# Moving the turn-back, the residual and the normalisation to other steps of the gate stage's loop

## The chip, the cores and the metric

The kernel runs on one NeuronCore of a Trainium2 chip. Its time is device microseconds of one execution; the number to compare is the median over runs. Each engine (TensorE or PE, VectorE or DVE, ScalarE or ACT, GpSimd or POOL, and SyncE or SP, which here only issues transfers) runs its own queue in order and is held only by the semaphores written into the program. PEld stands for TensorE's weight loads, which overlap its matmuls.

## The reference

A graph layer and a routed feed-forward layer over 12500 nodes with 256 features:

```
x = x + gnn(layernorm(x))        # edge messages summed per node, two linear layers, batch norm + relu
xf = layernorm(x)                # x is the residual x2 of the kernel
H = gelu(xf @ W1 + b1)           # 256 -> 1024
probs = softmax(H @ Wg + bg)     # 8 experts
assign = argmax(probs)
out = x + probs[e] * (H @ Wd[e] + bd[e])   for e = assign
```

## The kernel before

The program runs five stages one behind the other: it sorts the edges and sends messages, collects them per node, applies the two linear layers (lin), computes the gate (gate), and runs the experts (exp). The change lies in the stage gate, which takes the span from about 2122 to 2702 us.

gate works through 25 chunks of 512 nodes, numbered i, of which each has KC = 8 steps k; a step is one block of 128 of the 1024 hidden units. The order is written out by hand for each engine, in a function chunk(i, s, before) that all_chunks() calls, and s is the buffer half (i modulo 2). In a step, TensorE forms the product for block k in six matmuls (L2162; each factor is split into a high and a low part), transposes block k - 1 of the activations back (back(), L2109), and adds to the gate logits what block k - 2 gives (add_logits(), L2118 and L2119). ScalarE applies Gelu twice (L1913 into act_h, L1914 into the rounded act_hi) and copies the transposed block into the payload (keep_back(), L1899). VectorE forms act_lo, the remainder act_h - act_hi (keep_rest(), L2005).

Beside this, each chunk must be prepared ahead of its own steps:

- ScalarE writes the second layer's output with batch norm and relu, out2 (second_output(), L1882, two halves).
- TensorE turns it back to rows of nodes in PSUM ps_x (turn_back(), L2091, 8 transposes).
- VectorE adds the input x to it: the residual x2 (residual(), L1961). SyncE then loads the next x, as the buffer for x is single.
- VectorE takes mean and variance (moments(): four bn_stats and four bn_aggr, L1966, L1971), guesses the reciprocal root (guess()) and betters it three times (closer(): three small linked instructions each, L1983 to L1985), and writes the normalised rows xn (normalise(), L1991, four instructions).
- TensorE turns xn (turn_xn(), L2100, 8 transposes, again into ps_x); ScalarE and VectorE take its high part and remainder (keep_xnT(), L1889; keep_xnT_rest(), L1998). The first product of the chunk waits for the latter.

out2 and xn share one SBUF buffer (turns), and both transposes share the one ps_x, so these steps form a ring: second_output waits for the turn_xn before it, turn_back waits for keep_xnT_rest before it.

Before, in chunk i: normalise(i + 1) stands at k = 2 on VectorE, turn_xn(i + 1) at k = XN_AT = 4 on TensorE, second_output(i + 2) at k = 5 and 6 on ScalarE, turn_back(i + 2) and residual(i + 2) at k = 7.

For the chunk before, i - 1, VectorE picks the expert (choose(), k = 1), TensorE counts (count(), k = 3), VectorE finds the row of each token (find_places(), k = 3), and GpSimd scatters the payload rows with four indirect transfers (send(), L1858). GpSimd also copies x2 into the payload (L1869).

## Time and profile before

| | us |
|---|---|
| median of 3 runs | 3152.27 (3146.28 to 3158.3) |
| the profiled execution's own time | 3152.27 |
| its span, first to last instruction | 3150.5 |
| PE busy | 2823.8 (90%) |
| DVE busy | 2431.8 (77%) |
| ACT busy | 1641.5 (52%) |
| POOL busy | 793.1 (25%) |

The busy shares are means over five stages with different limits. How the stage gate stands has to be read from views limited to it: the windows view (busy time of each engine in a stretch), the waits (who waited for whom) and the timeline (instructions in order of time; a row gives start, duration, engine, line, what is written and read, how many were merged, and in brackets the idle time just before it and what ended it). In merged rows of PE the modelled ends overlap the next instruction, so the pace is read from the starts.

### The profile page before, as it was taken

What the parts mean: (1) busy time and instruction counts of PE and PEld (TensorE: products, weight loads), DVE (VectorE), ACT (ScalarE), POOL (GpSimd) and SP (SyncE); (2) the same over time, 40 slices, a digit from 0 to 9 for tenths busy, and PEclk for the clock granted to TensorE, in tenths of its full rate; (3) what the DMA queues carried; (4) which work ended last, traced back from release to release, by engine and by line L of the source; (5) the groups of instructions that cost most, each with busy time, mean ns of one, the idle gap of its engine ahead of it and who ended that gap; (6) DMA issues with size and microseconds to landing.
All of it is one profiled execution on the core that took longest, in us unless ns stands there. A gap on an engine that the chain in (4) does not pass through costs nothing. (4 is left out here: it accounts for less than half of the span.)

```text
span 3150.5 us, 70238 instructions
## 1 busy us (share of the span) xinstructions
PE 2823.8 (90%) x20200; PEld 2366.4 (75%) x20201; DVE 2431.8 (77%) x5978; ACT 1641.5 (52%) x3211; POOL 793.1 (25%) x733
## 2 busy tenths in 40 slices
PE   4676769999999969999999999888999999499998
PEld 2333359999898968888888887656777777399998
DVE  8887889988888858888888887776666666666665
ACT  3665148777777732222222223676777777633332
POOL 1000017777777730000000000121222222122222
PEclk9898889999999989999999999998999999699999
DMA  2332029999999989999899995002444444566664
GB/s 44 120 107 83 7 75 369 362 349 354 354 355 354 354 308 331 333 333 338 327 334 327 330 329 198 0 7 75 147 169 167 166 156 158 210 215 213 211 212 143
DMA packets 214808, 710.53 MB, mean 226 GB/s; under 512 B 28496, under 2 KB 104314, under 8 KB 189515
## 3 DMA queue, kind: packets, MB, share of 16 engines
q1 hardware_dynamic: 130778, 405.55, 37.9%
q0 software_dynamic: 83952, 304.02, 25.0%
q8 instruction: 40, 0.66, 0.1%
q14 instruction: 38, 0.30, 0.0%
HBM read 383.91 MB, written 340.05 MB: 230 GB/s over the span
## 5 line engine op out<-in xcount | busy, mean ns | idle before, releaser
L1409 PE MATMUL coll_ps_sum<-coll_rows,coll_hot 128*128 128x256 f32 x2940 | 658.4, 381 | 29.6 <-DVE coll_hot L1344 29.0
L1409 PEld LDWEIGHTS coll_ps_sum<-coll_rows,coll_hot 128*128 128x128 f32 x2940 | 549.7, 190 | 109.2 <-DVE coll_hot L1344 36.4
L915 POOL DMA_INDIRECT messages<-send_msg,send_to x448 | 525.0, 1172 | 166.1 <-issue 141.4
L1060 PE MATMUL send_ps_msg<-send_parts,send_pick 128*128 128x256 f32 x3584 | 538.8, 293 | 1.2
L1100 ACT ACTIVATE send_msg<-send_ps_msg 128x1024 f32<-128x1024 f32 x448 | 459.6, 1026 | 140.3 <-PE send_ps_msg L1060 138.9
L1060 PEld LDWEIGHTS send_ps_msg<-send_parts,send_pick 128*128 128x128 f32 x3584 | 456.1, 190 | 12.6 <-issue 4.9
L1344 DVE TENSOR_SCALAR coll_hot<-coll_nodes,coll_rows 128x128 f32<-128x128 f32 x1470 | 393.5, 341 | 2.9 <-DMA coll_rows<-messages 1.7
L963 DVE TENSOR_SCALAR send_pick<-send_ps_local,edges_down 128x512 fp32r<-128x512 f32 x448 | 334.6, 747 | 8.3 <-PE send_ps_local L1048 1.5
L1463 ACT ACTIVATE nodes_hid<-coll_ps_turned 128x256 f32 (+1 forms) x98 | 37.7, 384 | 551.4 <-PE coll_ps_turned L1241 551.4
L2005 DVE TENSOR_TENSOR gate_act_lo<-gate_act_h,gate_act_hi 128x512 fp32r<-128x512 f32 x200 | 141.8, 709 | 167.4 <-ACT gate_act_hi L1914 149.3
L1538 POOL CAST lin_x_hi<-lin_hT 128x1024 fp32r<-128x1024 f32 x25 | 29.1, 1162 | 948.6 <-ACT lin_hT L1674 895.5
L2462 PE MATMUL exp_ps_y<-exp_w_hi,exp_hT_hi 128*128 x840 | 244.5, 291 | 6.9 <-DVE exp_hT_lo L2416 6.9
L2353 ACT ACTIVATE exp_hT_hi<-exp_ps_t 128x1024 fp32r<-128x1024 f32 x105 | 107.8, 1027 | 260.5 <-PE exp_ps_t L2451 259.9
L2462 PE MATMUL exp_ps_y<-exp_w_lo,exp_hT_hi 128*128 x840 | 236.1, 281 | 0.0
L2462 PE MATMUL exp_ps_y<-exp_w_hi,exp_hT_lo 128*128 x840 | 235.9, 281 | 0.0
L1913 ACT ACTIVATE gate_act_h<-gate_ps_h,gating_b 128x512 f32<-128x512 f32 x200 | 138.5, 692 | 129.7 <-PE gate_ps_h L2162 127.7
L1455 ACT ACTIVATE coll_high<-coll_rows 128x256 fp32r<-128x256 f32 x392 | 166.6, 496 | 60.5 <-DMA coll_rows<-messages 57.5
L591 DVE TENSOR_REDUCE sort_place<-sort_banks 128x8 f32<-128x784 f32 x224 | 185.6, 866 | 10.3 <-PE sort_banks L766 9.3
L1048 PE MATMUL send_ps_local<-send_localT,edges_spread 128*128 128x128 f16 x1792 | 179.0, 223 | 7.8 <-DVE send_pick L963 4.8
L2326 POOL DMA_INDIRECT out_dram<-exp_res,exp_token x105 | 103.3, 984 | 326.9 <-DVE exp_res L2435 322.3
L1858 POOL DMA_INDIRECT regions<-gate_pay,gate_where_i x96 | 94.3, 982 | 328.4 <-DVEq L2041 306.4
L762 PE MATMUL sort_banks<-sort_offset,edges_spread 128*128 128x396 f16 x448 | 116.3, 345 | 66.3 <-DVE sort_place L591 61.2
(324 smaller groups left out, 5852.2 us busy)
## 6 DMA issues: line engine op xcount, KB each, us to landing
coll_rows<-messages SPq DMA_DIRECT2D x98, 1300.0 KB, 7.6
coll_rows<-messages SPq DMA_DIRECT2D x98, 1170.0 KB, 7.6
exp_pay<-regions SPq DMA_DIRECT2D x105, 646.0 KB
send_window<-node_rows SPq DMA_DIRECT2D x112, 128.0 KB, 6.0
node_rows<-sort_xn SPq DMA_DIRECT2D x25, 512.0 KB, 5.1
coll_own<-node_rows SPq DMA_DIRECT2D x98, 128.0 KB, 4.2
sort_xt<-in_x_dram SPq DMA_DIRECT2D x24, 512.0 KB, 4.4
layers_w<-in_x_dram SPq DMA_DIRECT2D x24, 384.0 KB
```

The source lines that it names most:

```text
L591: dve.tensor_reduce(place[:, n % BATCH, 2 * a0:2 * a1].rearrange("p (a u) -> p a u", u=2), ranks[:, a0:a1, 0:2 * NB].rearrange("p a (b u) ...
L915: pool.indirect_dma_start(out=runs_out[:, :], out_offset=bass.IndirectOffsetOnAxis(ap=to[:, s, q:q + 1], axis=0), in_=msg[:, s, q, :, :].r ...
L963: dve.tensor_scalar(pick[:, q * RUN:(q + 1) * RUN, :], ps_local[:, q % 2], k.down[:, 0:1], None, ALU.is_equal).then_inc(pick_ready, 1)
L1048: ins = pe.matmul(ps_local[:, q % 2, a, :], k.spread[:, q * RUN + a, :], localT[:, d, :], start=True, stop=True)
L1060: ins = pe.matmul(ps_msg[:, q % 2, a, :], pick[:, q * RUN + a, :], parts[:, s % 2, part, :], start=(part == 0), stop=(part == 1))
L1100: act.activation(msg[:, s, q, :, 0:D], ps_msg[:, q % 2, :, :], ACT.Copy).then_inc(kept, 1)
L1344: ins = dve.tensor_scalar(hot_of(s, j), nodes[:], node_of(u, j), weight_of(u, j), ALU.is_equal, ALU.mult)
L1409: ins = pe.matmul(ps_sum[:, s, 0:D], hot_of(s, j), features(u, j), start=(j == CX), stop=(j == CJ - 1))
L1455: ins = act.activation(high[:, s, j, :], features(u, j), ACT.Copy, scale=weight_of(u, j))
L1913: act.activation(act_h[:, k % 2, :], ps_h[:, k % 2, :], ACT.Gelu, bias=b_sb[:, k:k + 1]).then_inc(h_ready, 1)
L2005: dve.tensor_tensor(act_lo[:, k % 2, :], act_h[:, k % 2, :], act_hi[:, k % 2, :].bitcast(F32), ALU.subtract).then_inc(act_lo_ready, 1)
L2462: ins = pe.matmul(ps_y[:, s, 0:D], h[:, s, k, :], w[:, ds(e, 1), k, :].rearrange("p o f -> p (o f)"), start=(k == 0 and h is hT_hi and w i ...
```

## The change

TensorE's queue, the stretch of steps k = 4 and 5 in the loop. Here gate_ps_b is written by back(), gate_ps_x by turn_xn, gate_ps_h by the product and gate_ps_g by the logits. Before:

```order
L2109 MATMUL gate_ps_b<-all_ident,gate_act_h 128x128 x4
L2096 REGISTER_ALU
L2100 MATMUL gate_ps_x<-all_ident,gate_turns 128x128 x8
L2162 MATMUL gate_ps_h<-gate_xnT_hi,gate_w_hi 128x512
L2162 MATMUL gate_ps_h<-gate_xnT_lo,gate_w_hi 128x512
L2162 MATMUL gate_ps_h<-gate_xnT_hi,gate_w_lo 128x512
L2118 MATMUL gate_ps_g<-gate_act_hi,gate_wg_parts 16x512
L2119 MATMUL gate_ps_g<-gate_act_lo,gate_wg_parts 16x512
```

The same place after the change (lines are one or two higher; the first row is again back() of k = 3):

```order
L2110 MATMUL gate_ps_b<-all_ident,gate_act_h 128x128 x4
L2163 MATMUL gate_ps_h<-gate_xnT_hi,gate_w_hi 128x512
L2163 MATMUL gate_ps_h<-gate_xnT_lo,gate_w_hi 128x512
L2163 MATMUL gate_ps_h<-gate_xnT_hi,gate_w_lo 128x512
L2119 MATMUL gate_ps_g<-gate_act_hi,gate_wg_parts 16x512
L2120 MATMUL gate_ps_g<-gate_act_lo,gate_wg_parts 16x512
L2163 MATMUL gate_ps_h<-gate_xnT_hi,gate_w_hi 128x512
L2163 MATMUL gate_ps_h<-gate_xnT_lo,gate_w_hi 128x512
L2163 MATMUL gate_ps_h<-gate_xnT_hi,gate_w_lo 128x512
L2106 REGISTER_ALU
L2110 MATMUL gate_ps_b<-all_ident,gate_act_h 128x128 x4
L2101 MATMUL gate_ps_x<-all_ident,gate_turns 128x128 x8
```

The eight transposes of xn have moved behind the product of k = 5 and back() of k = 4.

VectorE's queue, from the remainder of the step in which normalise stands. Before, this is k = 2, and the step behind it begins with the last row:

```order
L2005 TENSOR_TENSOR gate_act_lo<-gate_act_h,gate_act_hi 128x512
L1983 SCALAR_TENSOR_TENSOR gate_half<-gate_rstd 128x4
L1984 TENSOR_TENSOR gate_half<-gate_half,gate_var 128x4
L1985 SCALAR_TENSOR_TENSOR gate_rstd<-gate_half,gate_rstd 128x4
L1983 SCALAR_TENSOR_TENSOR gate_half<-gate_rstd 128x4
L1984 TENSOR_TENSOR gate_half<-gate_half,gate_var 128x4
L1985 SCALAR_TENSOR_TENSOR gate_rstd<-gate_half,gate_rstd 128x4
L1989 REGISTER_ALU
L1991 TENSOR_SCALAR gate_turns<-gating_x,gate_mv,gate_rstd 128x256 x4
L2003 REGISTER_ALU
L2005 TENSOR_TENSOR gate_act_lo<-gate_act_h,gate_act_hi 128x512
L2030 TENSOR_TENSOR gate_place<-gate_ps_p,gate_first 128x32
```

After, the same instructions stand at k = 4, and the next remainder is followed by keep_xnT_rest:

```order
L2006 TENSOR_TENSOR gate_act_lo<-gate_act_h,gate_act_hi 128x512
L1984 SCALAR_TENSOR_TENSOR gate_half<-gate_rstd 128x4
L1985 TENSOR_TENSOR gate_half<-gate_half,gate_var 128x4
L1986 SCALAR_TENSOR_TENSOR gate_rstd<-gate_half,gate_rstd 128x4
L1984 SCALAR_TENSOR_TENSOR gate_half<-gate_rstd 128x4
L1985 TENSOR_TENSOR gate_half<-gate_half,gate_var 128x4
L1986 SCALAR_TENSOR_TENSOR gate_rstd<-gate_half,gate_rstd 128x4
L1990 REGISTER_ALU
L1992 TENSOR_SCALAR gate_turns<-gating_x,gate_mv,gate_rstd 128x256 x4
L2004 REGISTER_ALU
L2006 TENSOR_TENSOR gate_act_lo<-gate_act_h,gate_act_hi 128x512
L1999 TENSOR_TENSOR gate_xnT_lo<-gate_ps_x,gate_xnT_hi 128x1024
```

Normalise has moved two steps, turn_xn one.

The rest of the change, by engine: on VectorE, residual(i + 1) and half of the moments stand at k = 0, the other half with guess() at k = 2, one closer() at k = 3 behind find_places; on TensorE, turn_back(i + 1) stands at the end of k = 0, behind the last logits of the chunk before; on ScalarE, keep_xnT is at k = 5 and second_output(i + 2) at k = 6 and 7; on GpSimd, send(i - 1) stands ahead of the copy of x2 instead of behind it. The turn_back(1) and residual(1, 1) ahead of the loop fall away. Nothing is computed that was not computed before.

```diff
--- before.py
+++ after.py
@@ -78,7 +78,7 @@
 
 TURN_LOGITS_AT = 1
 COUNT_AT = 3
-XN_AT = 4
+XN_AT = 5
 
 
 def ds(start, size):
@@ -1862,13 +1862,14 @@
                         ).then_inc(sent[s], 16)
 
                 def chunk(i, s, before):
+                    if later(i):
+                        send(i - 1, 1 - s)
+
                     if later(i, 2):
                         pool.wait_ge(sent[s], 16 * CH * before)
                     pool.wait_ge(residual_ready, i + 1)
                     pool.sem_inc(pool_turn, 1)
                     pool.tensor_copy(pay[:, s, :, PAY_X:PAY_X + D], x2[:, s]).then_inc(x2_copied, 1)
-                    if later(i):
-                        send(i - 1, 1 - s)
 
                 all_chunks(pool, chunk)
 
@@ -1920,8 +1921,8 @@
                             keep_back(i - 1, 1 - s, KC - 1, None)
                         if k == 0 and later(i):
                             keep_logits(i - 1)
-                        if XN_AT < k <= XN_AT + DH and comes(i, 2):
-                            second_output(i + 2, k - XN_AT - 1)
+                        if k >= KC - DH and comes(i, 2):
+                            second_output(i + 2, k - (KC - DH))
 
                 for k in range(DH):
                     second_output(0, k)
@@ -2045,20 +2046,21 @@
                     for k in range(KC):
                         keep_rest(i, k)
                         if k == 0 and not is_last(i):
-                            moments(i + 1, 1 - s, 0, CH)
-                            guess()
+                            residual(i + 1, 1 - s)
+                            moments(i + 1, 1 - s, 0, CH // 2)
                         if k == 1 and later(i):
                             choose(i - 1, 1 - s)
-                        if k == 1 and not is_last(i):
+                        if k == 2 and not is_last(i):
+                            moments(i + 1, 1 - s, CH // 2, CH)
+                            guess()
+                        if k == 3 and later(i):
+                            find_places(i - 1, 1 - s)
+                        if k == 3 and not is_last(i):
                             closer()
-                        if k == 2 and not is_last(i):
+                        if k == 4 and not is_last(i):
                             closer()
                             closer()
                             normalise(i + 1, 1 - s)
-                        if k == 3 and later(i):
-                            find_places(i - 1, 1 - s)
-                        if k == KC - 1 and comes(i, 2):
-                            residual(i + 2, s)
                         if k == XN_AT and not is_last(i):
                             keep_xnT_rest(i + 1, 1 - s)
 
@@ -2070,7 +2072,6 @@
                     closer()
                 normalise(0, 0)
                 keep_xnT_rest(0, 0)
-                residual(1, 1)
                 all_chunks(dve, chunk)
                 steps.restart()
                 choose(LAST, 0)
@@ -2175,12 +2176,11 @@
                             turn_xn(i + 1)
                         if k == 0 and later(i):
                             add_logits(i - 1, KC - 1)
-                        if k == KC - 1 and comes(i, 2):
-                            turn_back(i + 2)
+                        if k == 0 and not is_last(i):
+                            turn_back(i + 1)
 
                 turn_back(0)
                 turn_xn(0)
-                turn_back(1)
                 pe.wait_ge(split, 1)
                 all_chunks(pe, chunk)
                 back(LAST, KC - 1)
```

## Rows read from the trace of the kernel before

**Rows 1.** Windows view: us, busy per engine (PE PEld DVE ACT POOL), clock, DMA.

```profile
2350.00:2440.00 90.00, 89.59 (x543) 68.29 (x542) 60.87 (x198) 67.74 (x114) 19.78 (x20) 1.00 0.45 164
```

**Rows 2.** Waits of PEld, 2160 to 2650: us in total, times, longest.

```profile
PEld gate_ps_x L2100 <- DVE gate_turns L1991: 7.7, 20, 0.9
PEld gate_ps_x L2091 <- ACT gate_turns L1882: 4.5, 22, 0.2
```

**Rows 3.** Timeline of PEld, one chunk: start, duration, engine, line.

```profile
2341.17 0.19 PEld L2162 LDWEIGHTS gate_ps_h<-gate_xnT_hi,gate_w_hi 128*128 128x128 f32 x1
...
2353.68 0.58 PEld L2109 LDWEIGHTS gate_ps_b<-all_ident,gate_act_h 128*128 128x128 f32 x4
2354.53 0.86 PEld L2100 LDWEIGHTS gate_ps_x<-all_ident,gate_turns 128*128 128x128 f32 x8 [0.27 <-DVE gate_turns L1991]
2355.36 0.19 PEld L2162 LDWEIGHTS gate_ps_h<-gate_xnT_hi,gate_w_hi 128*128 128x128 f32 x1
...
2357.11 0.58 PEld L2109 LDWEIGHTS gate_ps_b<-all_ident,gate_act_h 128*128 128x128 f32 x4
...
2363.30 0.19 PEld L2162 LDWEIGHTS gate_ps_h<-gate_xnT_hi,gate_w_hi 128*128 128x128 f32 x1
```

**Rows 4.** Timeline of ScalarE in the same chunk: k = 4, then k = 5.

```profile
2354.20 0.69 ACT L1913 ACTIVATE gate_act_h<-gate_ps_h,gating_b 128x512 f32<-128x512 f32 x1 [0.98 <-PE gate_ps_h L2162]
2354.78 0.68 ACT L1914 ACTIVATE gate_act_hi<-gate_ps_h,gating_b 128x512 fp32r<-128x512 f32 x1
...
2358.21 0.68 ACT L1914 ACTIVATE gate_act_hi<-gate_ps_h,gating_b 128x512 fp32r<-128x512 f32 x1
```

**Rows 5.** Timeline of VectorE in the same chunk, k = 0 to 5.

```profile
2345.54 1.39 DVE L1966 BATCH_NORM_STATS2 gate_stats<-gating_x 128x6 f32<-128x256 f32 x4
...
2347.79 0.17 DVE L1980 TENSOR_SCALAR gate_rstd<-gate_rstd 128x4 int32<-128x4 int32 x1
...
2350.32 0.16 DVE L2025 TENSOR_SCALAR gate_token<-gate_token 128x4 f32<-128x4 f32 x1
...
2351.31 0.69 DVE L2005 TENSOR_TENSOR gate_act_lo<-gate_act_h,gate_act_hi 128x512 fp32r<-128x512 f32 x1 [0.23 <-DVE gate_rstd L1985]
...
2353.10 1.38 DVE L1991 TENSOR_SCALAR gate_turns<-gating_x,gate_mv,gate_rstd 128x256 f32<-128x256 f32 x4
2354.39 0.69 DVE L2005 TENSOR_TENSOR gate_act_lo<-gate_act_h,gate_act_hi 128x512 fp32r<-128x512 f32 x1
...
2356.36 0.69 DVE L2005 TENSOR_TENSOR gate_act_lo<-gate_act_h,gate_act_hi 128x512 fp32r<-128x512 f32 x1 [0.33 <-DVE gate_first L2040]
...
2359.04 0.69 DVE L2005 TENSOR_TENSOR gate_act_lo<-gate_act_h,gate_act_hi 128x512 fp32r<-128x512 f32 x1 [0.85 <-ACT gate_act_hi L1914]
```

**Rows 6.** The residual's line: count, duration in ns min/median/max, first and last start.

```profile
L1961 DVE TENSOR_TENSOR gating_x<-layers_w,gate_ps_x x25: 1212/1215/1220, 2127.5 to 2652.8; 128x1024 f32<-128x1024 f32 x25
```

**Rows 7.** Timeline of GpSimd, first two of the four scatters.

```profile
2356.98 0.97 POOL L1858 DMA_INDIRECT regions<-gate_pay,gate_where_i  x1 [11.91 <-DVEq L2041]
2358.26 0.95 POOL L1858 DMA_INDIRECT regions<-gate_pay,gate_where_i  x1 [0.30 <-issue]
```

**Rows 8.** Timeline of TensorE at the start of the stage gate.

```profile
2139.08 1.94 PE L2091 MATMUL gate_ps_x<-all_ident,gate_turns 128*128 128x128 f32 x8 [2.58 <-ACT gate_turns L1882]
2140.68 0.78 PE L2162 MATMUL gate_ps_h<-gate_xnT_hi,gate_w_hi 128*128 128x512 f32 x1
2141.25 0.63 PE L2162 MATMUL gate_ps_h<-gate_xnT_lo,gate_w_hi 128*128 128x512 f32 x1
...
2144.59 0.39 PE L2162 MATMUL gate_ps_h<-gate_xnT_hi,gate_w_hi 128*128 128x512 f32 x1
2144.83 0.39 PE L2162 MATMUL gate_ps_h<-gate_xnT_lo,gate_w_hi 128*128 128x512 f32 x1
```

**Rows 9.** Timeline of TensorE in the sort stage, matmuls behind an idle time.

```profile
182.52 0.84 PE L762 MATMUL sort_banks<-sort_offset,edges_spread 128*128 128x396 f16 x2 [3.52 <-DVE sort_place L591]
...
206.81 0.51 PE L762 MATMUL sort_banks<-sort_offset,edges_spread 128*128 128x396 f16 x2 [1.67 <-DVE sort_place L591]
...
215.69 0.60 PE L762 MATMUL sort_banks<-sort_offset,edges_spread 128*128 128x396 f16 x2 [1.66 <-DVE sort_place L591]
216.09 0.87 PE L766 MATMUL sort_banks<-sort_hot,edges_rank 128*128 128x396 bf16 x2
```

## The prediction, made before the changed kernel was run

> **What bounds the kernel now.** I read first the windows view of the stage that the change edits, gate. In 2350 to 2440 us TensorE is busy 89.59 of 90 us at a granted clock of 1.00, while VectorE has work for 60.87 and ScalarE for 67.74 [rows 1]. So this stage ends when TensorE's queue ends, and a change inside it is worth what it does to TensorE's idle time. Then the waits of TensorE's weight loads (the loads show a gap that the pipelined matmuls hide): from 2160 to 2650 us they waited 7.7 us in 20 places for the normalised rows (L1991) and 4.5 us in 22 places for the second output (L1882) [rows 2]. That is 0.35 and 0.2 us in a chunk whose period, from one k = 0 to the next, is 2363.30 - 2341.17 = 22.13 us [rows 3]. All that a better order could win is therefore about 0.55 us in each of some 24 chunks, 13 us or 0.4% of the kernel. What it could lose has no such ceiling, so I then followed one chunk through the timeline, engine by engine, to see how long the normalised rows need from their first cause, and how far TensorE gets in that time.
>
> **The change, part by part.** No arithmetic is added or removed: in each chunk the same 8 + 8 transposes, the same activations and the same VectorE steps stand at other places. (VectorE's statistics are only cut in two.)
>
> 1. *turn_back and the residual, from k = 7 to the next chunk's k = 0.* Its 8 transposes hold TensorE's queue as long at either place (0.86 us for turn_xn's 8 [rows 3]). Before, they waited 0.2 us, since they followed ScalarE's second output closely [rows 2]. Now that output is written at k = 6 and 7, and TensorE comes to it one set of matmuls, one back() and one pair of logit matmuls later, over 2 us. That wait goes: -0.2 us a chunk. In exchange TensorE now comes to the logits of k = 7 one turn_back sooner; I allow 0.1 us a chunk for a wait there on VectorE's act_lo, which no row shows (0 and 0.4 are the ends: it is there in time, or late by half of the 0.86 us taken away).
>
> 2. *Normalise from k = 2 to k = 4, turn_xn from k = 4 to k = 5.* This is the term that decides. The rows go two steps later on VectorE, their reader only one step later on TensorE. Before, the start of the chain was the remainder of k = 2 and TensorE still had back(1), all of k = 3 with the count, k = 4 and back(3) to do. Now the chain starts at k = 4's remainder, and TensorE has only back(3), k = 5 and back(4) to do.
>  The supply: ScalarE takes k = 4's product as soon as TensorE has finished it, at 2354.20 after 0.98 us of idling, and has act_hi ready at 2354.78 + 0.68 = 2355.46 [rows 4]. VectorE starts such a remainder 0.15 us after (2359.04 against 2358.21 + 0.68 [rows 4, 5]). From the start of the remainder through two closer() and the four tensor_scalar to the end was 2351.31 to 2353.10 + 1.38 = 2354.48, 3.17 us [rows 5], and TensorE's load started 0.05 us after that, at 2354.53 [rows 3]. All of this now stands at k = 4: 2355.46 + 0.15 + 3.17 + 0.05 = 2358.83.
>  The reader: back(3) ends at 2353.68 + 0.58 = 2354.26. Without turn_xn there, k = 5 follows at once, and k = 5 with back(4) took 2357.11 + 0.58 - 2355.36 = 2.33 us [rows 3]. TensorE arrives at turn_xn at 2356.59. It waits 2358.83 - 2356.59 = 2.24 us.
>  Is VectorE free when act_hi of k = 4 comes? It had ended choose() at 2350.32 + 0.16 = 2350.48 [rows 5] and, with no closer() behind it, can take the remainder of k = 2 at 2350.6. Then 0.69 for it, 0.70 for half of the four bn_stats (1.39) and 1.03 for the aggregate and guess (2345.54 to 2347.96 is 2.42, less 1.39) [rows 5] lead to 2353.0. After a linked step 0.23 us pass before the next remainder (the idle time at 2351.31), so that of k = 3 starts at 2353.25; with find_places it takes 2356.36 - 0.33 - 2354.39 = 1.64 us [rows 5], one closer() 0.6 (three steps of 0.16 and their links), and 0.23 again: 2355.7, some 0.1 to 0.2 us after act_hi is there. The wait becomes 2.4 us. Its ends are 2.2 (VectorE in time) and 2.9 (the residual of 1.2 us [rows 6], now at k = 0, makes k = 1 late and nothing in between catches up).
>  The old wait of 0.35 us goes with the old place. Since the chain starts from TensorE's own k = 4, the wait is not a one-off that gives TensorE a lead or the others a reserve: it comes again in each chunk that has a successor, 24 times.
>
> 3. *The second output from k = 5 and 6 to k = 6 and 7* is 2 x 0.8 us of ScalarE in the same chunk. It makes the first activation of the next chunk late by up to 0.8 us. ScalarE waits for TensorE before most of its steps in this chunk, as the 0.98 us at 2354.20 [rows 4], and is level again by k = 2. Nothing on TensorE's path waits for k = 0's product for over 2 us. I cost it at nothing; with the cover gone it would be the 2.9 above.
>
> 4. *GpSimd: send before copy.* The scatters started at 2356.98, behind find_places, and are four of about 1.3 us [rows 7]. The copy of x2 now comes behind them, near the next chunk's k = 6, and its reader is the residual at the following k = 0, some 7 us on. Queued behind it is nothing before the next find_places. SyncE's queue is as it was; its next load of x still has one chunk from a residual to the next. Nothing.
>
> 5. *The prologue.* turn_back(1) leaves it. It started at 2139.08 and TensorE's first product behind it at 2140.68 [rows 8]. The remainder that this product waits for is one that turn_back(1) had to wait for too, so it was there by 2139.08: -1.6 us, once (at most the 2.58 us of waiting more).
>
> 6. *The granted clock.* The stage ran at 1.00 with no idle time of 1 us in it. Now it gets one of about 2.4 us in each chunk. What an idle time does is to be seen in the sort stage: behind one of 1.67 us the pairs of matmuls took 0.51 as before, behind another of 1.66 us the second took 0.87, behind one of 3.52 us 0.84 at once [rows 9]. Of 13 such idle times of 1.4 to 1.8 us between 160 and 305 us 5 were followed by the low level (1.2 GHz), and both of over 3 us. What a fall costs: at the start of gate 8 matmuls took 2144.59 - 2141.25 = 3.34 us at 1.2 GHz, and take 0.23 us each at 2.4 GHz, so 1.5 us are lost [rows 8]. The loss lies in TensorE's queue between one wait and the next and is not covered. From 0 of 24 to 24 of 24 falls that is 0 to 36 us; I take the share of the nearest rows, 10 of 24, 15 us.
>  The Trainium skill (TensorE: Matmul & The Clock Gate, "HAM oscillation — how this bites in real kernels") tells of a kernel in which every K-tile waited for its data and every one began at the low clock. By that rule all 24 waits would be paid for, and the sum would be 21 us more than mine. The trace agrees in that both idle times over 3 us were followed by 1.2 GHz, and differs for the shorter ones.
>
> **The sum.** Per chunk 2.4 - 0.35 - 0.2 + 0.1 = 1.95 us, x 24 = 46.8; less 1.6 for the prologue: 45.2; and 15 for the clock: +60 us. The profiled execution took 3152.27 us (its span 3150.5), which is also the median of the three runs. 3152.3 + 60 = 3212 us, 1.9% slower.
>
> **Rivals.**
> - *The stall without any fall of the clock.* The eight falls of thirteen that did not come speak for it, and that TensorE is dense before and behind the wait. 3152.3 + 45.2 = 3197 us.
> - *A fall in every chunk* (the rule above), or VectorE late in addition. For it: 2.4 us is longer than the idle times behind which 5 in 13 fell, and at over 3 us all did. 3152.3 + 45.2 + 36 = 3233 us; with the 2.9 us end 3245.
> - *A wait of half the size* (the chain shorter, because the steps between run closer together when VectorE is not behind). 1.2 us x 24 less 0.45 x 24 and 1.6 leaves +16: 3168 us. Against it: the 3.17 us are the sum of linked steps that were back to back already.
> - *Faster.* The normalised rows are there before TensorE comes to them at k = 5. It decides from the point where the time from k = 4's product to the end of normalise (4.6 us by rows 4 and 5) is below what TensorE has queued there, 0.58 + 2.33 = 2.9 us. Then both old waits go and nothing comes: -0.55 x 24 - 1.6 = -15 us, 3137 us. It would need ScalarE to have k = 4 a whole step sooner, and it cannot have it before TensorE computes it.
> - *The change doesn't do what it says.* The order of the instructions on TensorE and VectorE shows the moves, so this is left at nothing.
>
> **How the numbers follow.** Stall with some falls 0.5 (own range 3200 to 3226), without 0.2, with all or VectorE late 0.16, half the wait 0.08, faster 0.06. A measurement of this kernel can tell about 0.5% (16 us) from no change. Faster by over that: 0.04; within: 0.06 (half of the smallest stalls, and the weak end of the faster case); slower: 0.90. The range that leaves out half a wait and less, and an addition of several late steps, is 3182 to 3245 us.
>
> **What would show it.** In the profile of the changed kernel: TensorE's loads of turn_xn wait for VectorE's normalise (L1992 there) some 24 times by 2.2 to 2.9 us, 55 us in all; the wait for the second output is gone; the chunk's period is 24 us or more instead of 22.13; ScalarE waits for turn_xn by 3 us or so before its xnT_hi; the clock of the stage is under 1.00 where I am right on the falls. I am wrong if the wait at turn_xn is under 1 us, or if a new wait of TensorE stands at the logits, at k = 0's matmuls or at turn_back instead.

## The result: 1.75% slower, by one wait in each chunk

| | us |
|---|---|
| before, median of 4 runs | 3153.26 (3146.28 to 3158.3) |
| changed, median of 4 runs | 3207.71 (3205.88 to 3209.09) |
| ratio, with its 95% interval | 1.0175 (1.0164 to 1.0187) |
| the changed kernel's profiled execution | 3201.47 |

The forecast was 3212 us, between 3182 and 3245. What follows is read from the profiled execution, which was some 6 us shorter than the timed ones.

First the same stretch as in [rows 1], and the stage as a whole, in the windows view of the changed kernel (columns as there: us, busy time and instructions of PE, PEld, DVE, ACT and POOL, granted clock, share of the DMA engines, GB/s):

```profile
2350.00:2440.00 90.00, 82.99 (x493) 63.53 (x492) 53.83 (x164) 62.09 (x105) 15.91 (x17) 0.98 0.41 151
2188.00:2640.00 452.00, 409.89 (x2483) 314.37 (x2482) 280.59 (x897) 306.82 (x516) 88.16 (x91) 0.99 0.39 144
```

TensorE was busy for 89.59 of 90 us; now it stands idle for 7 of 90, and no other engine has become the bound: VectorE and ScalarE have less work in the stretch than before, since fewer steps fit into it. The waits of the weight loads say where the 7 us are, answering to [rows 2] (2160 to 2700 us; us in total, times, longest):

```profile
PEld gate_ps_x L2101 <- DVE gate_turns L1992: 56.3, 22, 2.6
```

This is the one row that matters (each of the others is 3.7 us or less in total, and at most 0.3 us at a time): turn_xn waits for normalise 2.56 us each time, where it waited 0.35. The row for the second output (L1882 before) has gone. The two engines that take the turned rows now wait as well, ScalarE for TensorE and VectorE for ScalarE; they wait because TensorE was late and add nothing:

```profile
ACT gate_xnT_hi L1890 <- PE gate_ps_x L2101: 55.0, 22, 2.5
DVE gate_xnT_lo L1999 <- ACT gate_xnT_hi L1890: 38.6, 22, 1.8
```

Now one chunk in order of time, VectorE, ScalarE, GpSimd and the weight loads from k = 4 on (start, duration, engine, line; in brackets the idle time and what ended it). It answers to [rows 3 to 5]:

```profile
2368.18 0.69 ACT L1914 ACTIVATE gate_act_h<-gate_ps_h,gating_b 128x512 f32<-128x512 f32 x1 [0.98 <-PE gate_ps_h L2163]
2368.76 0.68 ACT L1915 ACTIVATE gate_act_hi<-gate_ps_h,gating_b 128x512 fp32r<-128x512 f32 x1
2369.76 0.74 DVE L2006 TENSOR_TENSOR gate_act_lo<-gate_act_h,gate_act_hi 128x512 fp32r<-128x512 f32 x1 [0.23 <-DVE gate_rstd L1986]
2369.95 0.59 PEld L2110 LDWEIGHTS gate_ps_b<-all_ident,gate_act_h 128*128 128x128 f32 x4
2371.60 1.46 DVE L1992 TENSOR_SCALAR gate_turns<-gating_x,gate_mv,gate_rstd 128x256 f32<-128x256 f32 x4
2373.11 0.86 PEld L2101 LDWEIGHTS gate_ps_x<-all_ident,gate_turns 128*128 128x128 f32 x8 [2.57 <-DVE gate_turns L1992]
2374.52 1.05 POOL L1872 COPY gate_pay<-gating_x 128x1024 f32<-128x1024 f32 x1
```

ScalarE starts on k = 4's product at 2368.18 and has act_hi at 2369.44. VectorE comes to the remainder 0.32 us later, runs remainder, two closer() and normalise until 2373.06, and TensorE's load starts 0.05 us after. That is 4.93 us from ScalarE's start. TensorE's last load before it (back() of k = 4) ended at 2370.54, 2.36 us from ScalarE's start. The difference, 2.57 us, is the wait, and every length in it hangs on k = 4 of the same chunk. The period, from one turn_xn to the next, was 22.1 to 22.3 us in most chunks before and is 24.11 to 24.29 in 18 of the 23 periods behind the first; in the other five it is 25.64 to 25.84.

Those five are falls of the granted clock. In TensorE's timeline one of them looks so:

```profile
2274.47 1.09 PE L2101 MATMUL gate_ps_x<-all_ident,gate_turns 128*128 128x128 f32 x8 [2.34 <-DVE gate_turns L1992]
2275.88 0.63 PE L2163 MATMUL gate_ps_h<-gate_xnT_hi,gate_w_lo 128*128 128x512 f32 x1
2276.30 0.63 PE L2119 MATMUL gate_ps_g<-gate_act_hi,gate_wg_parts 128*16 128x512 f32 x1
...
2278.01 0.63 PE L2163 MATMUL gate_ps_h<-gate_xnT_hi,gate_w_lo 128*128 128x512 f32 x1
2278.44 1.00 PE L2110 MATMUL gate_ps_b<-all_ident,gate_act_h 128*128 128x128 f32 x4
...
2279.51 0.40 PE L2163 MATMUL gate_ps_h<-gate_xnT_lo,gate_w_hi 128*128 128x512 f32 x1
2279.74 0.39 PE L2163 MATMUL gate_ps_h<-gate_xnT_hi,gate_w_lo 128*128 128x512 f32 x1
```

The matmuls start 0.42 to 0.43 us apart (2275.88 to 2276.30, and 2278.01 to 2278.44), which is the level of 1.2 GHz, and 0.23 apart from 2279.51 on, at 2.4 GHz. The windows view shows the same by its clock column, for a chunk without and the next one with a fall:

```profile
2236.00:2260.00 24.00, 21.66 (x134) 16.65 (x133) 14.83 (x49) 16.52 (x28) 4.87 (x5) 1.00 0.36 132
2260.00:2284.00 24.00, 21.66 (x123) 16.28 (x123) 14.55 (x48) 14.93 (x26) 4.88 (x5) 0.93 0.35 132
```

TensorE is busy equally long in both, and gets through 123 matmuls in place of 134: a busy share does not show a low clock, the count and the clock column do. The long periods come at nearly equal distances, behind the waits number 1, 6, 11, 16 and 22 of the 24.

The account of the stage in these two profiles: 24 x 2.04 us (24.25 less the old mean of some 22.2) is 49.0; five falls at 1.58 us are 7.9; the prologue gives 1.6 back. That makes 55.3. From the first turn_xn to the last product the stage took 612.8 us after 557.9, 54.9 more. The two whole executions differ by 49.2 only, since the stages ahead of gate, which the change does not touch, ended 5.5 us earlier in this one; the medians differ by 54.5.

### The profile page after: what moved, and what is told of

It is laid out like the page before. It is cut to its first block and busy times, and to the rows that moved or that the text cites. A ratio compares the mean times of both kernels' runs of the same rounds, so it can differ in the third digit from the quotient of the medians.

```text
span 3199.7 us, 70228 instructions
## 1 busy us (share of the span) xinstructions
PE 2829.6 (88%) x20200; PEld 2375.4 (74%) x20201; DVE 2436.9 (76%) x5978; ACT 1639.5 (51%) x3211; POOL 791.5 (25%) x733
## 5 line engine op out<-in xcount | busy, mean ns | idle before, releaser
L2163 PE MATMUL gate_ps_h<-gate_xnT_hi,gate_w_hi 128*128 128x512 f32 x400 | 176.7, 442 | 2.6 <-DVE gate_xnT_lo L1999 2.6
```

Source lines behind the costliest of these rows:

```text
L2163: ins = pe.matmul(ps_h[:, k % 2, :], w[:, q, k * P:(k + 1) * P], a[:, s, q, :], start=(q == 0 and w is w_hi and a is xnT_hi), stop=(q == D ...
```

## The experiments

The theory: *normalise gained two steps of lateness and its reader one, so a wait of about one step of TensorE, less what was spare, comes back in each chunk; all the other moves cost nothing.* Against it stood that the clock's falls are the larger part, that the moved residual makes VectorE late, and that GpSimd's new order does. The kernels ran in three groups (e, f and g); each group had runs of the kernel before on its own chip (median 3148.87 in the e group, 3153.97 in f, 3152.66 in g), and each ratio is against those.

### One distance at a time: turn_xn a step later, or the VectorE chain at its old place

The diffs of e1 to e4, f3 and f4 are against the changed kernel.

```diff
-XN_AT = 5
+XN_AT = 6
```

> The changed kernel with turn_xn, keep_xnT and keep_xnT_rest one step later still (k = 6); VectorE's normalise stays at k = 4. My theory: the loss is the distance between normalise's supply and turn_xn, and a step is worth 2.33 us of TensorE's queue, so the wait of 2.57 us shrinks to about 0.25 us a chunk; the first product of the next chunk then waits some 0.3 us for keep_xnT_rest; the clock stays at its high level. 24 x (2.3 - 0.3) + 5 falls x 1.6 = 56 less: 3150 to 3160 us. Rival (the wait is only where a lack of VectorE's or ScalarE's time in the chunk shows, and would move to the next reader): the time stays within 10 us of 3207, with a new wait of 2 us at the next chunk's first product.

Measured: 3170.27 us, ratio 1.0071 (1.0054 to 1.0088). The waits of the loads, 2160 to 2700 us:

```profile
PEld gate_ps_h L2163 <- issue: 21.8, 20, 1.2
PEld gate_ps_x L2101 <- DVE gate_turns L1992: 6.0, 22, 0.3
```

The wait at turn_xn fell from 2.56 to 0.27 us, by 2.29, the length of a step. So the cause of the wait stands as told. But the kernel is not back at its old time, and above the 3160 us that I had expected at most: about 1.1 us a chunk stand at the first product of the next chunk, which needs keep_xnT_rest, where I had expected 0.3. VectorE and GpSimd ahead of it (and the load that waits):

```profile
2363.21 1.95 DVE L2006 TENSOR_TENSOR gate_act_lo<-gate_act_h,gate_act_hi 128x512 fp32r<-128x512 f32 x1 [0.51 <-ACT gate_act_hi L1915]
2363.55 1.05 POOL L1872 COPY gate_pay<-gating_x 128x1024 f32<-128x1024 f32 x1
2365.09 1.21 DVE L1999 TENSOR_TENSOR gate_xnT_lo<-gate_ps_x,gate_xnT_hi 128x1024 fp32r<-128x1024 f32 x1
2366.42 0.19 PEld L2163 LDWEIGHTS gate_ps_h<-gate_xnT_hi,gate_w_hi 128*128 128x128 f32 x1 [1.13 <-issue]
```

A remainder that takes 0.69 to 0.76 us elsewhere in this kernel takes 1.95, beside GpSimd's copy. The runs of the groups f and g take it up.

In e2 only the VectorE steps behind the residual go back to where they were (moments() and guess() whole at k = 0, closer() at k = 1, two closer() and normalise at k = 2); turn_xn stays at k = 5:

```diff
-                            moments(i + 1, 1 - s, 0, CH // 2)
+                            moments(i + 1, 1 - s, 0, CH)
+                            guess()
...
-                        if k == 4 and not is_last(i):
+                        if k == 2 and not is_last(i):
                             closer()
                             closer()
                             normalise(i + 1, 1 - s)
```

> The changed kernel with VectorE's statistics, closer() and normalise back at the steps where the kernel before has them (all of moments and guess at k = 0, now behind the residual; closer at k = 1; two closers and normalise at k = 2), all else as changed. My theory (the term is normalise's place against turn_xn's): no wait at turn_xn over 0.3 us. But VectorE now has residual, moments and choose in a row, so the remainder of k = 2 is late for the logits in k = 4 by up to 0.7 us and choose() for count() by 0.3: 3140 to 3165 us. Rival (the moved turn_back and residual are what costs): stays over 3190.

Measured: 3158.12 us, 1.0026 (1.0015 to 1.0037). No wait at turn_xn is left, the clock does not fall, and the period is 22.33 to 22.48 in most chunks. Some 46 of the 54.5 us have gone (0.0149 of the 0.0175) by moving VectorE's small steps alone. What is left of the loss is at the logits:

```profile
PEld gate_ps_g L2117 <- issue: 25.0, 35, 1.2
```

These are the logits of k = 2 and k = 3, not those of k = 7 for which the forecast allowed 0.1 us: in k = 3 the remainder stands behind the whole of normalise and the logits' load waits up to 1.2 us for it (the loads' wait overstates the loss: the period has grown by 0.2 us). In the changed kernel normalise stands two steps later, so that the remainder behind it is that of k = 5, whose logits TensorE reaches only behind its long wait at turn_xn.

### Is the wait really empty, and what does it do to the clock?

Into the wait, ahead of turn_xn, go matmuls whose result is written over: 8 of them in e3, 3 in f4. The wait ahead of them is for the half of ps_h that they use.

```diff
                         if k == XN_AT and not is_last(i):
+                            pe.wait_ge(act_hi_ready, KC * i + k)
+                            for _ in range(8):
+                                pe.matmul(ps_h[:, (k + 1) % 2, :], w_hi[:, 0, 0:P], xnT_hi[:, s, 0, :], start=True, stop=True)
                             turn_xn(i + 1)
```

> The changed kernel with 8 extra matmuls of 128x128 by 512 columns (1.85 us) on TensorE at k = 5 just before turn_xn, into the PSUM half that the next product overwrites; they compute nothing that is used. My theory: they fit into the idle time of 2.57 us, so the chunk's period stays at 24.25 us, TensorE's wait falls to 0.7 us, and the clock no longer falls (5 falls of 1.58 us gone): 3207 - 8 = 3199 us. Rival (TensorE has no spare time there; the wait is an effect of its own load): 24 x 1.85 = 44 us more. Second rival (the falls have nothing to do with the idle time): same time, falls as before.

> The changed kernel with 3 extra matmuls (0.69 us) instead of 8 in TensorE's wait at k = 5, so that about 1.9 us of it stay idle; they compute nothing that is used. What is asked is how the falls of the clock go with the idle time: 5 of 24 chunks fell at 2.57 us, none at 0.92. If the length counts by degrees: 1 to 3 chunks of 25.8 us among those of 24.25. If every idle time of over some 1 us has the same chance: 5 again.

Measured: e3 3201.49 us, 1.0166 (1.0149 to 1.0183); f4 3199.38 in one run. Windows view of e3, and then its waits:

```profile
2188.00:2640.00 452.00, 443.25 (x2656) 340.23 (x2655) 281.60 (x892) 311.56 (x525) 87.92 (x91) 1.00 0.40 146
```

```profile
PEld gate_ps_x L2101 <- DVE gate_turns L1992: 20.5, 23, 0.9
```

8 x 0.23 = 1.85 us of added work a chunk cost nothing: the period stays at 24.06 to 24.31 and the wait shrinks to 0.89 us. So TensorE's time there was spare, and the chain on VectorE sets the period. And with a wait of 0.9 us the clock fell in no chunk, nor with 2.07 us in f4 (its periods 24.07 to 24.29), where I had expected one to three falls or five. From the first turn_xn to the last product the stage took 604.2 us in e3 and 604.8 in f4, against 612.8 in the changed kernel: some 8 us less, which is what five falls cost (7.9), although TensorE has more work. By whole executions the saving is not shown: the ratios, 1.0166 for e3 and 1.0175 for the changed kernel, have intervals that overlap.

The other direction, one more closer() in k = 4:

```diff
                             closer()
                             closer()
+                            closer()
                             normalise(i + 1, 1 - s)
```

> The changed kernel with one closer() more (three linked VectorE instructions, 0.59 us) at k = 4 ahead of normalise. My theory: the chain is on the path from TensorE's k = 4 to its turn_xn, so each us in it is a us of the period: wait 3.15 us, period 24.85 us, 24 x 0.59 = 14 us more, and the clock falls oftener than in 5 of 24 chunks (half of them: +11 us): 3215 to 3245 us. Rival (VectorE's 0.59 us are absorbed, since VectorE is busy 62% of the stage): unchanged 3207.

Measured: 3234.09 us, 1.0255 (1.024 to 1.027).
Its waits, and then its windows view:

```profile
PEld gate_ps_x L2102 <- DVE gate_turns L1992: 66.3, 21, 3.2
```

```profile
2188.00:2640.00 452.00, 401.90 (x2367) 307.01 (x2366) 273.65 (x886) 294.90 (x496) 84.91 (x87) 0.97 0.38 139
```

Three linked steps of 0.16 us with their links lengthen the wait by 0.6 us and the period from 24.25 to 24.84: what VectorE's chain gains in length at this place, the kernel pays in full. 12 of the 23 periods behind the first are 26.30 to 26.46 instead, nearly every second one, and the clock column falls to 0.97. The four kernels together:

| wait at turn_xn, us | chunks behind which the clock fell | cost of one, us |
|---|---|---|
| 0.9 (e3) | 0 | |
| 2.1 (f4) | 0 | |
| 2.6 (changed) | 5 of 23, every fifth | 1.58 |
| 3.2 (f3) | 12 of 23, mostly every second | 1.59 |

### GpSimd's order

In e4 the copy of x2 goes ahead of the scatters again, the rest as changed:

```diff
-                    if later(i):
-                        send(i - 1, 1 - s)
-
...
                     pool.tensor_copy(pay[:, s, :, PAY_X:PAY_X + D], x2[:, s]).then_inc(x2_copied, 1)
+                    if later(i):
+                        send(i - 1, 1 - s)
```

> The changed kernel with GpSimd's order of before (copy of x2 ahead of the scatters). My theory: worth nothing, within 5 us of 3207. Rival (the later copy holds up the residual or the scatters, or slows VectorE beside it in the chain before normalise): 5 to 25 us faster.

Measured: 3211.33 us, 1.0193 (1.0167 to 1.0219), against 1.0175 (1.0164 to 1.0187) for the changed kernel: no difference that can be told. The wait at turn_xn is 56.0 us in 22 places. The stage takes 612.9 us in it, from the first turn_xn to the last product, as against 612.8. In the changed kernel this order costs nothing. That this does not hold elsewhere, the next kernels show.

### Only the turn-back and the residual moved, and then without GpSimd's new order

f1 takes from the change the moves of turn_back, residual, second_output and send; normalise stays at k = 2 and turn_xn at k = 4 (below, the core of its diff against the kernel before). g2 is f1 with the copy ahead of the scatters, as in e4's diff. g3 is the kernel before with nothing but send ahead of the copy.

```diff
                         if k == 0 and not is_last(i):
+                            residual(i + 1, 1 - s)
                             moments(i + 1, 1 - s, 0, CH)
                             guess()
...
-                        if k == KC - 1 and comes(i, 2):
-                            turn_back(i + 2)
+                        if k == 0 and not is_last(i):
+                            turn_back(i + 1)
```

> The kernel of before with the moves of turn_back, residual, second_output and GpSimd's order alone (normalise at k = 2, turn_xn at k = 4). My theory: these moves are worth little by themselves: the wait of 0.2 us for the second output goes, but the residual ahead of the moments makes VectorE late, so turn_xn waits some 0.85 us instead of 0.35 while the logits of k = 3 no longer do: a period of 22.2 us as before, 3145 to 3160 us. Rival (the moved turn_back carries a part of the loss, 10 us or more): over 3165.

Measured: 3167.14 us, 1.0042 (1.0027 to 1.0056), which is above what I expected. The waits of its loads, and then its timeline near one of the waits at the logits (VectorE, GpSimd, PEld):

```profile
PEld gate_ps_g L2117 <- issue: 17.7, 23, 0.8
PEld gate_ps_x L2099 <- DVE gate_turns L1992: 16.1, 23, 0.8
```

```profile
2368.37 2.10 DVE L2006 TENSOR_TENSOR gate_act_lo<-gate_act_h,gate_act_hi 128x512 fp32r<-128x512 f32 x1 [1.60 <-ACT gate_act_hi L1915]
2368.86 1.05 POOL L1872 COPY gate_pay<-gating_x 128x1024 f32<-128x1024 f32 x1
2370.58 0.09 PEld L2117 LDWEIGHTS gate_ps_g<-gate_act_hi,gate_wg_parts 128*16 128x16 f32 x1 [0.77 <-issue]
```

Two losses, then. The wait at turn_xn is 0.70 us a chunk, 0.35 before; the likely cause is the residual, which now stands ahead of the moments on a VectorE that has no gap of over 0.3 us between it and normalise, but no run moves the residual alone. And once a chunk a remainder of 2.10 us makes logits wait 0.77. Counted out in the timeline these are the logits of k = 6, which TensorE adds in the next chunk's k = 0; the text below calls them those of k = 7.

> The kernel of before with the moves of turn_back, residual and second_output alone (f1), with GpSimd's order of before. My theory: f1's wait of 0.77 us at the logits of k = 7 goes, that of 0.7 us at turn_xn stays: a period of 22.1 us, within 5 us of before. Rival (the same as for the other run): 3160 to 3170 us.

Measured: 3158.14 us, 1.0020 (1.0009 to 1.0031), with the period at 22.43 to 22.56 in most chunks where f1 had 22.85 to 22.96; I had expected 22.1. The waits of its loads:

```profile
PEld gate_ps_x L2098 <- DVE gate_turns L1991: 18.6, 23, 1.0
PEld gate_ps_g L2116 <- issue: 3.4, 20, 0.3
```

The 17.7 us at the logits have shrunk to 3.4, by the order of GpSimd's two jobs alone. The wait at turn_xn does not go (18.6 us in 23 places, 0.81 each, against 0.70), as expected: it has another cause.

> The kernel of before with GpSimd's scatters ahead of the copy and nothing else. The copy then falls near the remainder of k = 6. My theory: that remainder takes 2 us instead of 0.69, but its first reader on TensorE comes 1.9 us after its usual end, so most of it is hidden: 0 to 10 us slower than before. Rival (the order is worth nothing wherever it stands, as the run with the changed kernel's order undone said): 0, with all remainders at 0.69 us.

Measured: 3150.13 us, 0.9997 (0.9988 to 1.0006). Here the remainder is just as slow and nothing is lost (timeline of VectorE, GpSimd and PEld):

```profile
2359.97 2.02 DVE L2006 TENSOR_TENSOR gate_act_lo<-gate_act_h,gate_act_hi 128x512 fp32r<-128x512 f32 x1 [1.66 <-ACT gate_act_hi L1915]
2360.38 1.06 POOL L1872 COPY gate_pay<-gating_x 128x1024 f32<-128x1024 f32 x1
2361.06 0.86 PEld L2092 LDWEIGHTS gate_ps_x<-all_ident,gate_turns 128*128 128x128 f32 x8 [0.19 <-ACT gate_turns L1883]
2362.46 0.09 PEld L2119 LDWEIGHTS gate_ps_g<-gate_act_hi,gate_wg_parts 128*16 128x16 f32 x1
```

The remainder ends at 2361.99 and the logits' load comes at 2362.46 without a wait: turn_back, 0.86 us of loads, still stands ahead of these logits in the kernel before, and covers it. With turn_back moved to k = 0 that cover is gone.

### A version with the old distance

If the distance is what counts, normalise at k = 3 with turn_xn at k = 5 keeps the two steps of before, and the turn-back may move. f2 does that on VectorE: residual and half of the moments at k = 0, the other half, guess() and a closer() at k = 1, choose() at k = 2, two closer() and normalise at k = 3, find_places() at k = 4 (COUNT_AT = 4). All else is as in the changed kernel, GpSimd's order too. Of its diff against the changed kernel the core:

```diff
-                        if k == 4 and not is_last(i):
+                        if k == 3 and not is_last(i):
                             closer()
                             closer()
                             normalise(i + 1, 1 - s)
```

> The changed kernel with VectorE's chain spread so that no step is late: half of the moments at k = 0, the rest with guess and a closer at k = 1, choose at k = 2, two closers and normalise at k = 3, find_places at k = 4 and count at k = 4 on TensorE; turn_xn at k = 5. My theory: the start of normalise's chain at k = 3 leaves one step more than the changed kernel, so turn_xn waits 0.1 to 0.4 us and nothing else waits: a period of 21.8 to 22.0 us against 22.2 before, 5 to 10 us faster than before. Rival (the scatters, now one step later, hold up ScalarE's keep_back or GpSimd's copy holds up the residual): slower than before by some us with a new wait on a DMA or on the copy.

Measured: 3165.79 us, 1.0048 (1.0033 to 1.0063), not the gain that I had expected. No wait at turn_xn, as planned, but one at the logits; the waits, and then the timeline of VectorE, GpSimd and PEld:

```profile
PEld gate_ps_g L2118 <- issue: 28.1, 23, 1.3
```

```profile
2364.33 2.05 DVE L2006 TENSOR_TENSOR gate_act_lo<-gate_act_h,gate_act_hi 128x512 fp32r<-128x512 f32 x1 [1.64 <-ACT gate_act_hi L1915]
2364.78 1.04 POOL L1872 COPY gate_pay<-gating_x 128x1024 f32<-128x1024 f32 x1
2366.50 0.09 PEld L2118 LDWEIGHTS gate_ps_g<-gate_act_hi,gate_wg_parts 128*16 128x16 f32 x1 [1.25 <-issue]
```

g1 is f2 with the copy ahead of the scatters, as before the change.

> The version with VectorE's chain spread over k = 0 to 4 (f2), with GpSimd's order of before: the copy of x2 ahead of the scatters. In f2 TensorE waited 1.25 us a chunk at the logits of k = 7, for a remainder on VectorE that took 2.05 us instead of 0.69, beside GpSimd's copy. My theory: the copy's place is the cause, so with it elsewhere every remainder takes 0.69 us, nothing waits over 0.3 us, the period is 21.7 us against 22.2 before, and the kernel 8 to 14 us faster than before. Rival (ScalarE, with second_output at k = 6 and 7, is what makes the logits of k = 7 late): the wait of 1.25 us stays, 3160 to 3170 us.

Measured: 3140.47 us (3139.18 to 3147.4), ratio 0.9967 (0.9955 to 0.9978): faster than both kernels, than the changed one by 2% (0.9967 / 1.0175 = 0.980). Its windows view, and then the timeline of VectorE, PEld and GpSimd at two places of one chunk and the next:

```profile
2350.00:2440.00 90.00, 90.00 (x569) 70.02 (x567) 63.66 (x204) 68.63 (x117) 20.52 (x20) 1.00 0.45 164
```

```profile
2351.86 0.41 DVE L1991 TENSOR_SCALAR gate_turns<-gating_x,gate_mv,gate_rstd 128x256 f32<-128x256 f32 x1
...
2352.51 0.91 PEld L2099 LDWEIGHTS gate_ps_x<-all_ident,gate_turns 128*128 128x128 f32 x8
...
2364.06 1.04 POOL L1869 COPY gate_pay<-gating_x 128x1024 f32<-128x1024 f32 x1 [4.22 <-DMA regions<-gate_pay,gate_where_i]
2364.81 0.83 DVE L2005 TENSOR_TENSOR gate_act_lo<-gate_act_h,gate_act_hi 128x512 fp32r<-128x512 f32 x1 [0.35 <-ACT gate_act_hi L1914]
```

TensorE is busy for all of the 90 us and starts 569 matmuls in them, where it was 543 [rows 1]; the period is 21.67 to 21.71 behind the first. The normalised rows are done at 2351.86 + 0.41 = 2352.27, 0.24 us ahead of the load. The copy waits for the transfers of the chunk before last and lands beside the moments; only the end of it touches a remainder, which takes 0.83 us, and that is covered. From f2 to g1 the reordering of one copy is worth 1.18 us a chunk, 28 us in 24; the ratios differ by 0.0081, 26 us.

## Why the prediction came out as it did

*What bounds it.* TensorE's queue, as read from [rows 1 to 3]. e3 and f3 show it from both sides: in the changed kernel work added to TensorE ahead of turn_xn is free, work added to VectorE's chain is paid one for one, and the place at which the two meet is turn_xn.

*Step 2, the wait.* 2.4 us predicted (2.2 to 2.9), 2.56 measured; net of the old waits 1.95 against 2.04 a chunk. TensorE's side was right to 0.03 us (2.36 from ScalarE's start, against 2356.59 - 2354.20 = 2.39). VectorE's side took 0.1 to 0.2 us longer than forecast. It came 0.17 us late to the remainder, as worked out, though not by the path that was worked out: ahead of the remainder of k = 2, at 2364.57, VectorE had been idle for 1.19 us waiting for ScalarE's act_hi, so it was ScalarE and not choose() that set its start there. The chain took 3.30 us, not the 3.17 of [rows 5]. Part of this is the chunk that was read: before, the chain took 3.17 and 3.26 us in turn. The rest goes with GpSimd's scatters, two of which now lie beside the chain: in the changed kernel, e3, e4 and f4, where they do, it takes 3.30 in every chunk; in f2 and g1, where they do not, 3.17 and 3.26 in turn as before. No run moves the scatters alone. e1 and e2 show the cause by either end of the distance: a step more for the reader, or the old place for the chain, and the wait is 0.27 us or nothing.

*Step 1, turn_back.* The 0.2 us for the second output went, as said. The 0.1 us for the logits of k = 7 was paid neither in the changed kernel (none of the logits' waits is over 0.3 us) nor in g1, which has no stall at turn_xn. Coming one turn_back sooner costs nothing by itself, but it takes the cover from a slow remainder: f1 and f2 lose 0.77 and 1.25 us there, f1 at the logits of k = 6 and f2 at those of k = 7. My upper end of 0.4 us was too small for them, since I had built it from the 0.86 us of transposes taken away and not from what VectorE's remainder might take there.

*Step 3, ScalarE.* Nothing, as costed: 24.25 less 2.56 plus the 0.35 and 0.2 of before is 22.24, the old period, and leaves no room for another cost.

*Step 4, GpSimd.* "Nothing" was right for this kernel (e4) and wrong in its reasoning. I had asked only who waits for the copy and what is queued behind it, not which VectorE instruction runs beside it. In the changed kernel the copy starts at 2374.52, where VectorE is waiting for xnT_hi until 2375.41, so the stall that the change made also hid what its GpSimd order costs. Take the stall away and it comes out: 1.18 us a chunk between f2 and g1.

*Step 5, the prologue.* From the start of the first turn_xn to the first product were 2140.68 - 2134.54 = 6.14 us and are 2133.58 - 2129.04 = 4.54: -1.6 us, as said.

*Step 6, the clock.* This is the term that was mis-sized. Ten falls at 1.5 us, 15 us, were predicted; there were five at 1.58, 7.9 us. The cost of one was right. The share of 5 in 13 came from idle times of 1.4 to 1.8 us in the sort stage [rows 9] and did not carry over: in gate, 23 idle times of about 2.1 us (f4, one run) had no fall behind them. What TensorE does around the idle time differs, since its matmuls in gate stand without a gap before and behind it; no run separates this from other reasons. Nor do the falls in gate look like a chance that each wait takes by itself: they come at regular distances, about every fifth chunk in the changed kernel and in e4, mostly every second in f3. What sets the distance stays open. The Trainium skill (TensorE: Matmul & The Clock Gate, "HAM oscillation — how this bites in real kernels") tells of a kernel that began cold in every K-tile, behind waits of some 3 to 5 us. The waits of gate are shorter, and a rule of "every time" does not hold for them: at 2.6 us a fifth of the chunks fell, at 3.2 about half, and the share goes up steeply between 2.1 and 3.2 us. The trace of the kernel before agrees with the page for the longer ones: between 160 and 305 us there are three idle times of over 3 us (3.04, 3.52 and 6.12; the forecast spoke of two), and all three were followed by the low level.

*The sum.* +60 predicted, +54.5 by the medians: 2.2 us more for the waits (49.0 against 46.8), 7.1 less for the clock. The two errors have opposite signs. The median lies between my forecast and the rival without any fall (3197 us), nearer to the former; f4, with the stall and no falls, took 3199.38.

*The rival "faster"* needed the normalised rows within 2.9 us of k = 4's product. (This 2.9 counts from the load of back(3), at 2353.68; from ScalarE's start, as the 4.6 beside it, it is 2.39.) g1 shows that its price was right: with no wait left at either place the gain is 12.2 us by the medians (ratio 0.9967), and I had worked out 15. It is reached with the chain at k = 3 and two steps of distance, not by a faster chain.

## What to carry to other kernels

Write the distance between the engine that supplies and the one that reads in steps of the loop, for each value that crosses; moving the reader by one and the supplier by two turns spare time into a wait that comes in every iteration, as the chain starts from the reader's own last product and nobody can run ahead. When a wait is found harmless, or a move free, look whether another stall covers it: three costs here (the logits, the slow remainder, the residual ahead of the moments) were invisible in the changed kernel and showed in the versions without its big wait. And when a GpSimd instruction changes its place, read which VectorE instructions will run beside it.

## What the hardware showed that was not expected

*A VectorE instruction with two inputs in SBUF and a GpSimd copy do not run side by side: one of them stands still.* keep_rest takes 0.69 us (median 692 ns in every kernel). Beside the copy it took 1.95 (e1), 2.02 (g3), 2.05 (f2) and 2.10 us (f1). Taken back from its end, its own 0.69 us start 0.13 to 0.14 us ahead of the copy's recorded end in all four: in f2 2364.33 + 2.05 - 0.69 = 2365.69, and the copy ends at 2365.82. In g1, where it starts late in the copy, the same sum gives 2364.95 against 2365.10, and it is only 0.14 us longer. That is what it looks like if VectorE does not share but waits, and then runs whole. The longest in a kernel (2160 to 2640 us for the two below; count, min/median/max in ns) is a quick way to see it, where a mean over 170 would hide it; of f2, and then of g1:

```profile
L2006 DVE TENSOR_TENSOR gate_act_lo<-gate_act_h,gate_act_hi x169: 679/692/2070, 2159.5 to 2638.9; 128x512 fp32r<-128x512 f32 x169
```

```profile
L2005 DVE TENSOR_TENSOR gate_act_lo<-gate_act_h,gate_act_hi x177: 679/692/879, 2161.7 to 2639.2; 128x512 fp32r<-128x512 f32 x177
```

The Trainium skill (SBUF — State Buffer, "Who interferes with whom") says that a VectorE instruction with two SBUF inputs contends with a GpSimd instruction that reads SBUF, and that whoever issues first holds the shared ports for its whole instruction. The traces agree in that one waits for the other entirely, and g2 shows the other direction, where VectorE is first and GpSimd waits:

```profile
2368.32 0.69 DVE L2005 TENSOR_TENSOR gate_act_lo<-gate_act_h,gate_act_hi 128x512 fp32r<-128x512 f32 x1 [1.65 <-ACT gate_act_hi L1914]
2368.53 1.39 POOL L1869 COPY gate_pay<-gating_x 128x1024 f32<-128x1024 f32 x1 [4.41 <-DMA regions<-gate_pay,gate_where_i]
```

Here the remainder keeps its 0.69 us, and the copy's usual 1.04, taken back from its end, start at 2368.88, 0.13 us ahead of the remainder's end at 2369.01. The same holds in all 19 chunks of this trace in which the two overlap (the copy takes 1.24 to 1.47 us). The residual, which begins at 2368.93 and has one input in PSUM, takes its usual 1.21 us beside this copy. On who is first e1, f1, f2 and g3 do not fit by the records: in all four cases VectorE's record begins 0.34 to 0.49 us before the copy's, the copy takes no longer than its usual 1.04 to 1.06 us, and VectorE is the one that waits. In these four the copy follows directly on a scatter, in g2 it starts behind an idle time. Records of GpSimd are rough, so which of the two had the ports first in the four stays open.

*A stall can leave the clock up.* 2.1 us of idle time in each 24.2 us of otherwise dense matmuls left the granted clock at 1.00 through the whole stage (f4, one run); half a microsecond more brought it down at every fifth, and 1.1 us more at about every second.
